# A first layer in six steps of 128 rows instead of seven of 117 and 78, with twelve squares through row quarters

**Trace summary.** The page is one execution under the profiler, slowest core; times in us unless marked ns, Lnnn a source line. Parts: engine busy times, 40 slices in busy tenths (PEclk is TensorE's granted clock), DMA queues, the critical chain, the costliest instruction groups (busy, mean ns, idle before and its releaser), DMA issues.

```text
span 434.1 us, 9987 instructions
## 1 busy us (share of the span) xinstructions
PE 400.7 (92%) x4156; PEld 386.8 (89%) x4156; DVE 233.0 (54%) x389; ACT 138.8 (32%) x254; POOL 239.9 (55%) x238
## 2 busy tenths in 40 slices
PE   0717999998999999999999999999999999999987
PEld 0617999998999999999999999999999999999976
DVE  0767978669345744547354844556453834534111
ACT  3151035422523243333423223334333232322321
POOL 6777778777777777777777777777600000000000
PEclk9977899999999999999999999999999999999999
DMA  5864897874355316540454215540453024330000
GB/s 166 241 146 116 213 226 199 219 229 128 97 150 168 94 21 183 179 126 8 121 163 145 84 46 182 161 119 8 138 181 118 18 72 159 116 100 2 0 2 2
DMA packets 42699, 52.57 MB, mean 121 GB/s; under 512 B 9426, under 2 KB 22526, under 8 KB 42399
## 3 DMA queue, kind: packets, MB, share of 16 engines
q1 hardware_dynamic: 34361, 48.73, 36.9%
q0 software_dynamic: 7488, 1.93, 4.1%
q10 hardware_dynamic: 806, 1.28, 1.2%
HBM read 13.56 MB, written 0.00 MB: 31 GB/s over the span
## 4 chain that ended last, share of the span: by engine, by line
PE 76%; DMA 7%; POOL 5%; issue 4%; DVE 3%; SPq 3%; ACT 2%; DVEq 0%
PE acc L704 38%; PE top_ps L752 14%; PE wide L735 7%; POOL rows_sb L372 5%; DMA a_sb<-s_sb 4%; PE wide L683 4%; PE top_ps L776 3%; SPq L277 3%; PE xg_ps L752 2%; PE xg_ps L717 2%; DMA b_sb<-s_sb 2%; PE wide L820 2%; PE top_ps L767 1%; PE top_ps L766 1%; DVE z_sb L472 1%
## 5 line engine op out<-in xcount | busy, mean ns | idle before, releaser
L372 POOL DMA_INDIRECT rows_sb<-in_tbl,ids_sb x234 | 239.7, 1024 | 73.2 <-issue 71.0
L704 PE MATMUL acc<-w_sb,z_sb 117*128 117x128 f32 (+1 forms) x1792 | 232.8, 278 | 2.9 <-DVE z_sb L472 2.7
L704 PEld LDWEIGHTS acc<-w_sb,z_sb 117*128 117x128 f32 (+1 forms) x1792 | 215.1, 193 | 6.7 <-issue 4.7
L472 DVE TENSOR_TENSOR z_sb<-b_sb,a_sb 117x512 f32<-117x512 f32 x192 | 129.9, 695 | 97.0 <-PE acc L704 86.8
L604 ACT COPY g_sb<-wide 128x320 f32<-128x320 f32 x124 | 74.5, 752 | 63.8 <-PE wide L735 59.3
L752 PE MATMUL top_ps<-g_sb,w_sb 128*128 128x128 f32 x546 | 72.2, 275 | 0.0
L752 PEld LDWEIGHTS top_ps<-g_sb,w_sb 128*128 128x128 f32 x546 | 66.5, 192 | 0.0
L597 ACT COPY x1g_sb<-acc 128x512 f32<-128x512 f32 x32 | 18.8, 586 | 96.7 <-PE acc L704 80.2
L472 DVE TENSOR_TENSOR z_sb<-s_sb,a_sb 78x512 f32<-78x512 f32 x32 | 22.0, 689 | 34.4 <-DMA a_sb<-s_sb 19.2
L735 PE MATMUL wide<-xd_sb,x1g_sb 32*128 32x80 f32 x1024 | 36.4, 278 | 3.7 <-ACT x1g_sb L597 2.0
L735 PEld LDWEIGHTS wide<-xd_sb,x1g_sb 32*128 32x128 f32 x1024 | 31.7, 186 | 8.3 <-ACT x1g_sb L597 3.8
(11 more groups left out here) (85 smaller groups left out, 209.2 us busy)
## 6 DMA issues: line engine op xcount, KB each, us to landing
b_sb<-s_sb SPq DMA_DIRECT2D x95, 234.0 KB
a_sb<-s_sb SPq DMA_DIRECT2D x179, 78.0 KB
rows_sb<-in_tbl,ids_sb POOLq DMA_INDIRECT x234
small_ids_sb<-in_small_ids SPq DMA_DIRECT2D x2, 1152.0 KB
hot_ids_sb<-in_hot_ids SPq DMA_DIRECT2D x5, 384.0 KB
w_sb<-in_w SPq DMA_DIRECT2D x2, 640.0 KB
wt_sb<-in_wt SPq DMA_DIRECT2D x2, 512.0 KB
a_sb<-s_sb ACTq DMA_DIRECT2D x13, 78.0 KB
```

The lines of the kernel that those rows point to most:

```text
L372: nc.gpsimd.indirect_dma_start(rows_sb[:, u, f * DIM:(f + 1) * DIM], None, tables[f], bass.IndirectOffsetOnAxis(ap=ids_sb[:, t, f:f + 1], ...
L472: nc.vector.tensor_tensor(z_sb[0:rows, slot, :], shifted, a_sb[0:rows, q % 2, n, :], ALU.mult).then_inc(z_ready, 1)
L704: last = nc.tensor.matmul(acc[c % 2][:, g * OUT:(g + 1) * OUT], z_sb[0:rows, slot, g * 128:(g + 1) * 128], w0_sb[0:rows, s, :], start=(s = ...
```

**Old kernel.**

- median of 3 runs: 438.22 us (438.15 to 438.87)
- the profiled execution's own time: 436.24 us
- its span: 434.1 us
- TensorE matmuls busy: 400.7 us (92% of the span)
- VectorE busy: 233.0 us (54%)
- ScalarE busy: 138.8 us (32%)
- GpSimd busy (gathers): 239.9 us (55%)
- first layer's matmuls, L704: 232.8 us, 1792 instructions
- pair sums' matmuls, L735: 36.4 us, 1024 instructions
- chain that ended last: TensorE 76%, DMA 7%, GpSimd 5%, VectorE 3%, ScalarE 2%
- granted TensorE clock: 0.984 of full speed (mean)

**Computes.**

```python
e = stack([tbl_f[ids[:, f]] for f in range(39)], axis=1)          # 1024 x 39 x 16
def layer(X0, Xi, W):                                              # W: (39 * rows of Xi) x 128
    z = einsum('bmd,bnd->bdmn', X0, Xi).reshape(B, 16, -1)
    return einsum('bdp,po->bod', z, W)                             # 1024 x 128 x 16
x1 = layer(e, e, W0); x2 = layer(e, x1, W1)
h = concatenate([x1.sum(-1), x2.sum(-1), dense_ctx], axis=1)
h = maximum(h @ W_top1 + b_top1, 0); h = maximum(h @ W_top2 + b_top2, 0)
y = h @ W_top3
```

**Patch.** Six steps multiply copies of 117 rows and fill the lower 117 rows of a slot; the other eleven rows of each of the six slots come from `near_sb`: 78 products (39 squares and 39 pairs) that VectorE makes in one operation, of which 66 are loaded by one DMA into rows 117 to 127 of the chunk's six slots. The twelve squares left over are computed a second time, in 32-row quarters (`squares`), and weighed by four matmuls of 32 rows (`left_over`) into free columns of the four banks of the pair sums. ScalarE copies these columns to `left_sb`; VectorE, not ScalarE, adds them to the finished chunk and writes `x1g_sb`. The slots are two sets of six instead of a ring of seven, and the work of the other layers is put at other steps. The weights are laid out to match (not shown).

```diff
-TURNS = (13, 0, 26)
+TURNS = (0, 13, 26)
 FORWARD = (0, 7)
 SHIFTS = (0, 1, 2, 3)
-PAIRED = [(0, 0), (0, 1), (0, 2), (0, 3), (1, 1), (1, 2), (1, 3)]
+PAIRED = [(0, 1), (0, 2), (0, 3), (1, 1), (1, 2), (1, 3)]
 STEPS = len(PAIRED)
 STACK = len(TURNS) * FIELDS
-ROWS = [STACK if shift else 2 * FIELDS for _, shift in PAIRED]
+EXTRA = 128 - STACK
+NEAR = 2 * FIELDS
+LEFT = NEAR - EXTRA * STEPS
...
-Z_RING = 7
+Z_SLOTS = 2 * STEPS
...
-SUM_AT = {(1, 5): 4, (1, 6): 4, (2, 1): 4, (2, 2): 4, (2, 5): 4, (2, 6): 4,
-          (3, 1): 4, (3, 2): 4, (3, 3): 4, (3, 4): 3}
-H1_AT = [(3, 6), (0, 1)]
+SUM_AT = {(1, 4): 4, (1, 5): 4, (2, 1): 4, (2, 2): 4, (2, 4): 4, (2, 5): 4, (3, 1): 5, (3, 2): 5, (3, 3): 5}
+H1_AT = [(3, 5), (0, 1)]
 ADD_AT = (1, 2)
-H2_AT = [(0, 5), (0, 6)]
+H2_AT = [(0, 4), (0, 5)]
...
-SELECT_AT = [(2, 0), (2, 1), (2, 2), (2, 2)]
+SELECT_AT = [(2, 5)] * PARTS
 NEXT_SELECT_AT = [(0, 3), (1, 2)]
-REPEAT_AT = [(2, 1), (2, 3)]
+REPEAT_AT = (3, 0)
...
@@ -329,12 +335,24 @@
                 for j in range(len(TURNS)):
                     if c or j == 2:
                         load_turned(sp, t, q, 0, j)
+                if c > 1:
+                    load_extra(c - 1)
                 for shift in SHIFTS[1:]:
                     if c or shift != FIRST_BY_ACT:
                         load_shifted(sp, t, q, shift)
                 for j in range(len(TURNS)):
                     if c >= CHUNKS or c == j == 0:
                         load_turned(sp, t, q, 1, j)
+                if c == 0:
+                    load_extra(0)
+
+            def load_extra(c):
+
+                sp.wait_ge(near_ready, c + 1)
+                wait(sp, w0_done, STEPS * (c - 1))
+                slots = slice(c % 2 * STEPS, (c % 2 + 1) * STEPS)
+                sp.dma_start(z_sb[STACK:, slots, :],
+                             near_sb[LEFT:, :]).then_inc(extra_in[c % 2], 16)
...
+            def near_products(t, q):
+
+                c = CHUNKS * t + q
+                dve.wait_ge(a_in[q % 2][0], 16 * len(TURNS) * (c // 2 + 1))
+                if c:
+                    dve.wait_ge(extra_in[(c - 1) % 2], 16 * ((c - 1) // 2 + 1))
+                nc.vector.tensor_tensor(near_sb[:, :], rows_of_x(t, q, 0, NEAR), a_sb[0:NEAR, q % 2, 0, :], ALU.mult
+                                        ).then_inc(near_ready, 1)
+
+            def squares(t, q):
+
+                c = CHUNKS * t + q
+                wait(dve, left_done, c - 1)
+                for g in range(GROUPS):
+                    b0 = (q * GROUPS + g) * GROUP
+                    x = s_sb[0:PART, t % 2, b0:b0 + GROUP, :].rearrange("r b d -> r (b d)")
+                    nc.vector.tensor_tensor(squares_sb[g * PART:(g + 1) * PART, c % 2, :], x, x, ALU.mult
+                                            ).then_inc(squares_ready, 1)
+
+            def keep_x1g(c):
+
+                dve.wait_ge(w0_done, STEPS * (c + 1))
+                dve.wait_ge(left_ready, GROUPS * (c + 1))
+                wait(dve, g_done, c - 1)
+                nc.vector.tensor_tensor(x1g_sb[:, c % 2, :, :], acc[c % 2][:, :].rearrange("p (g n) -> p g n", g=GROUPS),
+                                        left_sb[:, :].rearrange("p (g n) -> p g n", g=GROUPS), ALU.add
+                                        ).then_inc(x1g_ready, 1)
+
             def product(t, q, s):
 
                 c = CHUNKS * t + q
-                rows, slot = ROWS[s], s % Z_RING
-
                 chunks = c // 2 + 1
                 n, shift = PAIRED[s]
-                if shift <= 1:
+                if shift == 1:
                     dve.wait_ge(a_in[q % 2][n], 16 * len(TURNS) * chunks)
-                if shift and n == 0:
+                if n == 0:
                     dve.wait_ge(b_in[q % 2][shift - 1], 16 * chunks)
-                wait(dve, w0_done, STEPS * c + s - Z_RING + 1)
-                shifted = b_sb[:, q % 2, shift - 1, :] if shift else rows_of_x(t, q, 0, rows)
-                nc.vector.tensor_tensor(z_sb[0:rows, slot, :], shifted, a_sb[0:rows, q % 2, n, :],
-                                        ALU.mult).then_inc(z_ready, 1)
+                wait(dve, w0_done, STEPS * (c - 1))
+                nc.vector.tensor_tensor(z_sb[0:STACK, c % 2 * STEPS + s, :], b_sb[:, q % 2, shift - 1, :],
+                                        a_sb[:, q % 2, n, :], ALU.mult).then_inc(z_ready, 1)
...
             def chunk(t, q):
 
                 c = CHUNKS * t + q
+                near_products(t, q)
+                squares(t, q)
+                if c >= 2:
+                    keep_x1g(c - 2)
                 for s in range(STEPS):
                     product(t, q, s)
                     if s == DIAGONAL_AT and q % 2:
@@ -507,7 +552,7 @@
                         for k in range(PARTS):
                             if (q, s) == SELECT_AT[k] and selected_by_chunks(t + 1, k):
                                 small_select(t + 1, picked_first(t + 1) + k, wide[k])
-                        if (q, s) == REPEAT_AT[t > 0]:
+                        if (q, s) == REPEAT_AT:
                             repeat(t + 1)
...
@@ -528,7 +573,9 @@
                 small_select(1, k, next_banks[k])
             for t, q in every_chunk:
                 chunk(t, q)
+            keep_x1g(CHUNKS * TILES - 2)
             add_context(TILES - 2)
+            keep_x1g(CHUNKS * TILES - 1)
...
-            def keep_x1g(c):
-
-                act.wait_ge(w0_done, STEPS * (c + 1))
-                wait(act, g_done, c - 1)
-                nc.scalar.copy(x1g_sb[:, c % 2, :, :], acc[c % 2][:, :].rearrange("p (g n) -> p g n", g=GROUPS)
-                               ).then_inc(x1g_ready, 1)
-
-            def keep_g(c):
-
-                act.wait_ge(g_done, c + 1)
-                for r in range(PARTS):
-                    nc.scalar.copy(kept_samples(c)[:, r], summed(r)).then_inc(g_ready, 1)
+            def keep_left(c, r):
+
+                nc.scalar.copy(left_sb[:, r * OUT:(r + 1) * OUT], wide[r][:, SUMS:SUMS + OUT]).then_inc(left_ready, 1)
+
+            def keep_sums(c, r0, r1):
+
+                act.wait_ge(left_done, c + 1)
+                wait(act, x1g_ready, c)
+                wait(act, g_done, c)
+                for r in range(r0, r1):
+                    if c:
+                        nc.scalar.copy(kept_samples(c - 1)[:, r], summed(r)).then_inc(g_ready, 1)
+                    keep_left(c, r)
...
@@ -628,11 +676,11 @@
                     wait(act, z_ready, STEPS * c)
                     for j in range(len(TURNS)):
                         load_turned(act, 0, c + 1, 1, j)
-                if c:
-                    keep_x1g(c - 1)
-                    keep_g(c - 1)
+                keep_sums(c, 0, 2)
                 if q == 0 and t >= 2:
                     keep_h1(t - 2)
+                keep_sums(c, 2, PARTS)
+                if q == 0 and t >= 2:
                     keep_h2(t - 2)
                 if q == 1 and t >= 2:
...
             def weigh(c, s):
 
                 pe.wait_ge(z_ready, STEPS * c + s + 1)
                 if s == 0:
+                    pe.wait_ge(extra_in[c % 2], 16 * (c // 2 + 1))
                     wait(pe, x1g_ready, c - 1)
                     if c < 2:
                         pe.wait_ge(block_masked, banks + next_banks.index(acc[c]) + 1)
-                rows, slot = ROWS[s], s % Z_RING
+                slot = c % 2 * STEPS + s
                 for g in range(GROUPS):
                     last = nc.tensor.matmul(acc[c % 2][:, g * OUT:(g + 1) * OUT],
-                                            z_sb[0:rows, slot, g * 128:(g + 1) * 128], w0_sb[0:rows, s, :],
+                                            z_sb[:, slot, g * 128:(g + 1) * 128], w0_sb[:, s, :],
                                             start=(s == 0 and g == 0),
                                             stop=(s == STEPS - 1 and g == GROUPS - 1))
                 last.then_inc(w0_done, 1)
+
+            def left_over(c):
+
+                t, q = divmod(c - 1, CHUNKS)
+                pe.wait_ge(squares_ready, GROUPS * (c + 1))
+                if c:
+                    pe.wait_ge(left_ready, PARTS * c)
+                    wait(pe, g_ready, PARTS * (c - 1))
+                    if q == 1 and t + 1 < TILES:
+                        pe.wait_ge(block_masked, banks_before(t + 2))
+                    if q == 2 and t + 1 < TILES:
+                        pe.wait_ge(s_ready, 4 * (t + 2))
+                for g in range(GROUPS):
+                    part = slice(g * PART, (g + 1) * PART)
+                    last = nc.tensor.matmul(wide[g][:, SUMS:SUMS + OUT], squares_sb[part, c % 2, :],
+                                            w0_sb[part, STEPS, :], start=True, stop=True)
+                last.then_inc(left_done, 1)
...
-                t, q = divmod(c, CHUNKS)
                 pe.wait_ge(x1g_ready, c + 1)
                 pe.wait_ge(xd_ready, c + 1)
                 wait(pe, g_ready, PARTS * c)
-                if q == 1 and t + 1 < TILES:
```

(60 more changed lines are left out.)

**Outcome.** Slower: a run takes 13.2% more time than it did.

The changed kernel takes 496.79 us (median of 4 runs, 495.41 to 499.25) against 438.55 us for the kernel before, run beside it: a ratio of 1.132, 95% interval 1.126 to 1.138. It is 58 us slower. The profiled execution spans 493.4 us, against 434.1.

The account below looks back on a forecast made before the run. TensorE, busy for 92% of the span, was taken to set the pace. From 438.2 us, minus 17 for removed matmul work, plus 33 for stops at seven tile borders and 3 at the start, gave 457 us, range 446 to 471.

Parts of the forecast that it names:

- The clock: In TensorE's pauses: should the granted clock fall there, the time would be more than forecast; no size in the sum.
- The gain: TensorE, each of 32 chunks: a four-matmul step (0.93 us) goes, 32-row matmuls (0.4 us) come; net 0.53 us, 17 us in all.
- The stop at the borders: Seven tile borders: TensorE stands 4.7 us at the pair sums for VectorE's sum, queued behind near products and squares; 33 us.
- The start: Kernel start: the first step also waits for a load of the eleven added rows behind the near products; about 3 us.
- The way to the other side: Tile borders: shifted copies land before VectorE needs them, the pauses vanish, 424 us; chance of faster 0.1.

**Why the prediction was wrong.**

It had the direction (slower) but said 457 us, in a range up to 471; measured were 496.8.

- **The main cause.** New waits of TensorE, and half clock behind them. It waited 40.5 us more than in the kernel before, some 30 us of it at seven tile borders, where it stood for 4.2 to 4.6 us and then worked for 6 to 10 us at half clock. Two new waits lie there one upon the other: the load of the eleven added rows, issued in order behind the next tile's loads (14.4 us after its rows were made), and the finished chunk's sum, in order on VectorE behind the near products (the operation that makes the added rows), which wait for the next tile's copies. With the load alone moved ahead the kernel took 485.7 us and a wait of 3.3 to 4.7 us turned up at the pair sums; with the sum alone moved ahead, 502.4; with both, 467.7. With the sum moved ahead and the loads given to ScalarE it took 480.0. The late load hid the late sum. Of the 27 us that were then left over the kernel before (441.1 beside it), most hangs on the same load in other places: with both moved and the rows loaded only for the first chunk, and no waits for later loads, the kernel took 446.4 us.
- **The clock: the step that failed.** "Should the clock fall in these pauses, it would be more" stood outside the sum, at a price of nothing. It did fall, behind every border: 8.7 us at 0.50 behind one wait of 4.5 us. With 18 needless matmuls in the wait it stayed at 1.00 and a later tile took 51.3 us instead of 53.9, though TensorE had more to do. In the sum of one border, 54.5 = 45.3 + 4.5 of waiting + some 4.7 for the clock. Over the whole kernel TensorE was busy for 18.2 us more though an estimated 22 us of work had gone, so the clock cost about 40 us. The other terms nearly make up for each other: 40.5 us of added waiting where the prediction had 36, and 22 us gained where it had 17. So the clock alone parts 457 from 497. By the granted clock of the windows, about 29 us of it were lost at the seven borders and about 10 in the first two tiles.

  The trace of the kernel before showed such a fall: behind the wait of 2.75 us before its very first step, and 1.66 us of work at 1.00, TensorE was granted 0.50 for 3.4 us (busy us and instruction count of TensorE, its weight loads, VectorE, ScalarE and GpSimd, then granted clock, DMA share, GB/s):

```profile
43.90:47.30 3.40, 3.40 (x18) 3.39 (x17) 3.17 (x7) 0.00 (x0) 2.79 (x3) 0.50 0.70 201
```

  The rows that the prediction took show the step before the fall and not the ones after it. As a price, that row would have given 1.7 us a pause, 12 us at seven borders and 469 us in all, still short of what was measured: the borders lost 3.0 to 4.8 us each.
- **The gain: right way, too small.** It said 0.53 us a chunk, 17 us. Where nothing waited, a tile took 45.3 us (with the rows loaded only once) against 48.1, 0.69 us a chunk, an estimated 22 us in all.
- **The stop at the borders: right size by luck, wrong cause.** It said 4.7 us at the pair sums, for the sum behind the near products. Measured were 4.2 to 4.6 us, one step earlier, for the load. That the load of the added rows stands behind the wait for the next tile in SyncE's program could have been read from the changed kernel; the prediction looked at this load only for the first chunk. Its own mechanism was there, just behind: with the load moved ahead it came out at 3.3 to 4.7 us, 3.7 on average.
- **The start: too small.** It said 3 us. The first step came 4.4 us later (46.63 for 42.24), after a wait of 7.7 us instead of 2.75, ran at half clock, and the third tile began 33 us late (161.3 for 128.3 at its transposes of `x`). At about 6 us a border two borders make 12 of that; the other 21 or so are the start and further waits of 1.0 to 2.4 us in the first two tiles.
- **The way to the other side** (copies that land before VectorE needs them) did not come about: with the load moved ahead, the near products at the border waited 10.12 us for those copies.

That waits between pieces of matmul work are paid a second time in clock is what the Trainium skill tells under "TensorE: Matmul & The Clock Gate", section "HAM oscillation — how this bites in real kernels": there a wait for a DMA ahead of each piece of work throttles the engine anew every time. This trace agrees, with 6 to 10 us of work at half clock behind each of the seven waits. On the load, "DMA: Bandwidth & Descriptors", section "Anatomy of one DMA — SWDGE (gpsimd) path", of the Trainium skill says that DMA engines do not wait on semaphores: the issuing sequencer does, before dispatch. That section is on DMAs issued by GpSimd; here SyncE issues the load. The row in which SyncE stood for 16.5 us at the next tile's transposes, with the ready rows' load behind it, agrees.

Left open: the last 8 us of the kernel with both moved and the rows loaded only once (446.4 for 438.1). They lie in its first two tiles: its third tile began 21.7 us later than in the kernel before (150.0 for 128.3), and more than half of that is won back behind it. The waits there, at the first step (10.2 us) and for the sum at the second tile (7.7 us) above all, with half clock behind them, are large enough, but none was taken away by itself.

**What to carry to other kernels.**

A small load that is put into a queue between large ones inherits every wait ahead of it, and so does an operation moved to another in-order engine: follow the new chain (make, load, use) at each border of the schedule, not only in the middle of a tile and at the start. Where one wait is found, ask what would end last without it; where two waits end nearly together, a run that mends one can gain little or nothing though both are causes, so mend them together too. And when an engine that sets the pace gets a pause of some microseconds, price the clock behind it as a term of the sum, from a pause that the trace already has; such a price can be too low, as it would have been here.

**What the runs showed of the hardware that had not been expected.**

- Shorter pauses too were followed by half clock, but not always. In the changed kernel a wait of 2.40 us before the pair sums at 126.48 was followed by clock 0.51 from 128.2 to 131.6; with both the load and the sum moved ahead, waits of 1.31 and 1.09 us within one chunk were followed by 0.53 from 252.7 to 259.5. In that same run waits of 0.97 and 1.04 us at the next border were not (1.00 from 300.0 to 312.0), nor was one of 1.14 us at 102.01 in the kernel before (1.00 from 102.0 to 110.0). What decides it stays open. The window of the changed kernel:

```profile
128.20:131.60 3.40, 3.40 (x17) 3.40 (x17) 3.40 (x6) 2.56 (x8) 2.79 (x3) 0.51 0.07 7
```

The window with both moved ahead:

```profile
252.70:259.50 6.80, 6.80 (x49) 6.58 (x46) 3.05 (x6) 2.13 (x6) 5.24 (x6) 0.53 0.57 154
```

- Nearly all of the half clock fell on work and not on the pause that led to it: at the border from 247.5 the mean was 0.89 over the 4.5 us in which TensorE did nothing, so about 1 us of it at 0.5, and 0.50 over the 8.7 us in which it worked; over the waits of the other six borders it was 0.76 to 1.00.
- Work that nobody needs made the kernel faster: with 18 matmuls, 4.18 us of TensorE, in each of the seven waits the changed kernel went from 496.8 us (495.4 to 499.3) to 482.5, a single time.
